# A four-layer cross-attention kernel: new program orders in two layers, and a feed-forward stage prepared beside the attention ahead of it

### Which function is being tuned?

```python
# layer 0: 32 query heads of 8, 8 key heads, keys = context
q, k, v = x @ Wq + bq, ctx @ Wk + bk, ctx @ Wv + bv
x = layernorm(softmax(q k^T / sqrt(8) + mask) v @ Wo + bo + x) * gamma + beta
# layer 1: 16 heads of 16, keys = context and the rows themselves (320)
h = concat([ctx, x])
a = softmax(masked(x @ q_w, h @ k_w) / 16) (h @ v_w) @ out_w + out_b + x
x = gelu(rmsnorm(a) @ mlp_w1 + b1) @ mlp_w2 + b2 + x          # 256 -> 1024 -> 256
# layer 2: one head
x = x + alpha * (softmax(x w_q (ctx w_k)^T / 16) (ctx w_v)) @ w_o
# layer 3: twice, 16 heads of 128, 64 keys and one bias key
x = x + attention_n(layernorm(x), ctx)                         # n = 1, 2
x = x + gelu(layernorm(x) @ w_fc1 + b_fc1) @ w_fc2 + b_fc2     # the last feed-forward stage
```

### Which lines change?

Layer 0: the shared slots (`slot0`, `tail0`) go; every engine has a list of its own, read by `steps0`. A word such as `T1` is a step and its number: unit or tile 1 of the batch of this turn, `N-2` a tile of the batch before. Steps of units count four to a batch, steps of tiles two.

```diff
-        def tail0(slot, first, after):
...
+        PER_UNIT, PER_TILE = "STVBCOEM", "HPNYXRG"
+        def steps0(order):
+            for turn in range(-3, B + 3):
+                for word in order.split():
+                    step, per = word[0], 4 if word[0] in PER_UNIT else 2 if word[0] in PER_TILE else 1
+                    n = int(word[1:]) + per * turn
+                    if 0 <= n < per * B:
+                        yield step, n // per, n % per
# TensorE: T transposes of weights, S scores, V values, B heads back, H heads turned,
# P projection, N normalized rows turned, Q queries
+            for step, i, k in steps0("T1 N-2 S4 V1 H-1 S5 P-1 B0 B1 T2 S6 V2 N-1 T3 H0 S7 V3 P0 T4 Q2 B2 V4 B3"):
# ScalarE: Q queries, C and O copies out of PSUM, E exponentials, N and H columns of rows
+            for step, i, k in steps0("Q1 O0 C1 N-2 H-1 O1 E2 C2 E3 O2 N-1 C3 H0 E4 O3 E5 C4"):
# VectorE: M maxima, H heads divided, Y sum and statistics, N normalized rows, Q low part of queries
+            for step, i, k in steps0("N-2 Q1 H-1 M4 Y-1 H0 N-1 M5 M6 Y0 M7"):
# GpSimd: M shift by the maxima, K keys, R root, G scaled rows, X bias
+            for step, i, k in steps0("R-2 G-4 K1 M2 X0 G-3 M3 R-1 M4 M5 X1"):
```

```diff
-        SLOT = ("U U V U U Q U h U q U K U U k N U n P U P U P U P U P U B0 B1 b0 U P U P U V P U P U b1 P U h "
-                "T P U P U t V P U P U W P U h J w j P U P U P U P U P U U V M h m r").split()
+        SLOT = ("U U k h K U U V U U Q U q U P U P U N U P U n P U P U B0 U P U B1 b0 U P P U V b1 U P U P P U P U T U t P U P P "
+                "U U J h h U P U V j U U W w P U U P r m V M P P h").split()
```

```diff
+        FEED = 8
+        def feed(a, i, k):
+            s = 2 * i + k - FEED
+            if not a or s < 0:
+                return []
+            out = [("N", s), ("A", s)] if s < QC else []              # normalized rows; high part of w_fc1
+            out += [("T", s - 1), ("a", s - 1)] if 1 <= s <= QC else []  # their transposes; low part of w_fc1
+            out += [("X", 0)] if s == QC else []                      # high part of the input
+            out += [("x", 0)] if s == QC + 1 else []                  # low part of the input
+            out += [("C", s - QC), ("c", s - QC)] if QC <= s < QC + 4 else []  # high, low part of w_fc2
+            return out
# TensorE, scores of a row tile
+                    for move, tile in feed(a, i, k - 3) if k >= 3 else feed(a, i - 1, k - 1):
+                        if move == "T":
+                            pe.wait_ge(AM[1]["xc"].sem, AM[1]["xc"].at(0, tile))
# TensorE, batch of the attention
                         rows_out(i, k, 0)
+                        for move, tile in feed(a, i, k):
+                            if move == "T":
+                                if k + 3 < left:
+                                    wait(A3["normed"], i, k + 3)
+                                mlp_turn(0, tile, bank=6)
                         rows_out(i, k, 1)
# TensorE, after the attention
-            pe.wait_ge(D3t["rows"].sem, attn_end(D3t["rows"], 1))
-            pe.wait_ge(A3["copied_b"].sem, attn_end(A3["copied_b"], 1))
+            pe.wait_ge(D3t["shifted_bias"].sem, attn_end(D3t["shifted_bias"], 1))
             mlp_products(1, m3)
# TensorE, mlp_products: the transposes of chunk 0 go; the waits come after the second up-product
+                        if m and i == 0 and f == 1:
+                            pe.wait_ge(D3t["rows"].sem, attn_end(D3t["rows"], 1))
+                            pe.wait_ge(A3["copied_b"].sem, attn_end(A3["copied_b"], 1))
```

More of the change, by code:

```diff
@@ L677, in heads0, with normed_turned0 @@
                 last.then_inc(E0["heads"].sem, 1)
[L679 to L682, removed]
+            def normed_turned0(i, c):
+                wait(D0t["normed"], i, c)
+                if c == 0 and i + 2 < B:
+                    wait(D0t["q_low"], i + 2)
                 for kt in range(KT):
-                    last = tr(ps[:, 7, kt * P:(kt + 1) * P], rows[:, kt * P:(kt + 1) * P], ident)
-                last.then_inc(t.sem, 1)
@@ L687, in slot0 @@
[L687 to L711, removed]
@@ new lines, in normed_turned0, with heads_turned0 @@
+                    last = tr(ps[:, 7, kt * P:(kt + 1) * P], xn0[c][:, kt * P:(kt + 1) * P], ident)
+                last.then_inc(E0["normed_turned"].sem, 1)
+            def heads_turned0(i, c):
+                wait(D0t["heads"], i, c)
+                wait(A0["normed_turned"], i, c - 1)
+                if i == c == 0:
+                    wait(D0t["q_low"], 1)
+                for kt in range(KT):
+                    last = tr(ps[:, 7, kt * P:(kt + 1) * P], ao0[:, kt * P:(kt + 1) * P], ident)
+                last.then_inc(E0["heads_turned"].sem, 1)
@@ L713, in project1, with projected0 @@
+            def projected0(i, c):
+                wait(A0["heads_turned"], i, c)
+                for kt in range(KT):
+                    last = mm(ps[:, 7, 0:D], aoT0[:, kt, :], wt(w0, W0, "wo")[:, kt, :], start=kt == 0, stop=kt == KT - 1)
+                last.then_inc(E0["projected"].sem, 1)
             def project1(i, name, bank):
@@ L736, in values_ctx1 @@
                 last.then_inc(ppe.sem, ppe.did("v1"))
[L738 to L758, removed]
+            for step, i, k in steps0("T1 N-2 S4 V1 H-1 S5 P-1 B0 B1 T2 S6 V2 N-1 T3 H0 S7 V3 P0 T4 Q2 B2 V4 B3"):
+                if step == "Q":
+                    if i == 1:
+                        wait(D0t["q_low"], 0)
+                        pe.wait_ge(dma_xT, 16)
+                    elif i:
+                        wait(D0t["sums"], i - 2, 0)
+                    queries0(i)
+                    if i == 0:
+                        keys_ctx1()
+                elif step == "S":
+                    scores0(i, k)
+                elif step == "T":
+                    if i == k == 0:
+                        wait(A1["k_ctx"], 0)
+                        pe.wait_ge(pdv.sem, pdv.now(0, "v0"))
+                    turn0(i, k)
+                elif step == "V":
+                    values0(i, k)
+                    if i == B - 1 and 1 <= k < 1 + EARLY:
+                        early1(k - 1)
+                    elif i == B - 1 and k == 1 + EARLY:
+                        values_ctx1()
+                elif step == "B":
+                    heads0(i, k)
+                elif step == "H":
+                    heads_turned0(i, k)
+                elif step == "P":
+                    projected0(i, k)
+                elif step == "N":
+                    normed_turned0(i, k)
             def unit1(i, u):
@@ L886, in _, with mlp_turn @@
                         maxima_turned1(i)
-            def mlp_turn(i, t):
+            def mlp_turn(i, t, bank=None):
                 wait(DM[1]["normed"], i, t)
-                wait(AM[1]["xc"], i, t - 2)
+                wait(AM[1]["xc"], i, t - (2 if bank is None else 1))
+                bank = 6 + t % 2 if bank is None else bank
                 for kt in range(KT):
-                    last = tr(ps[:, 6 + t % 2, kt * P:(kt + 1) * P], hnm[t % 2][:, kt * P:(kt + 1) * P], ident)
+                    last = tr(ps[:, bank, kt * P:(kt + 1) * P], hnm[t % 2][:, kt * P:(kt + 1) * P], ident)
                 last.then_inc(EM[1]["turned"].sem, 1)
@@ L1188, in _, with keys_ctx1 @@
             act.wait_ge(dma_k, 32)
[L1189 to L1199, removed]
+            def keys_ctx1():
+                act.wait_ge(dma_xT, 16)
+                wait(E1["k_ctx"], 0)
+                for mt in range(KT):
+                    last = copy(tc1[:, mt, :], ps[:, 4 + mt, :], bias=pvec("L1_bk", mt))
+                last.then_inc(A1["k_ctx"].sem, 1)
+                wait(A1["k_ctx"], 0)
+                copy(pc1[:, 0, :, :], tc1[:, :, :]).then_inc(A1["k_ctx_high"].sem, 1)
             def queries0(i):
                 wait(E0["q"], i)
+                wait(E0["scores"], i, -1)
                 for mt in range(KT):
@@ L1221, in weights0 @@
                 exp(p0[u][:, :], p0[u][:, :]).then_inc(A0["weights"].sem, 1)
[L1223 to L1252, removed]
@@ L1254, in _, with turned0 @@
-            weights0(0, 0)
-            for u in range(4):
-                slot0(0, u, first=True)
-            for i in range(1, B - 1):
-                for u in range(4):
-                    slot0(i, u)
-            for u in range(4):
-                slot0(B - 1, u, final=True)
-                if 1 <= u < 1 + EARLY:
-                    own1(u - 1, "q", 2 * u - 2)
-                    own1(u - 1, "k", 2 * u - 1)
-            for u in range(4):
-                slot0(B, u, after=True)
+            def turned0(i, u):
+                wait(E0["values"], i, u - 2)
+                for half, name in ((0, "a"), (1, "b")):
+                    wait(E0[f"turned_{name}"], i, u)
+                    last = copy(pT0[u % 2][:, 4 * half:4 * half + 4, :], ps[:, 4 + half, :].rearrange("p (k n) -> p k n", k=4))
+                last.then_inc(A0["high"].sem, 1)
```

(185 more changed lines are left out.)

157 lines of the change are left out of this document (31 added, 126 removed).

### What does the profiler show before the change?

How to read it: one execution, slowest core, us unless ns; L and a number is a source line. 1 busy time by engine, 2 the same in 40 slices (tenths; PEclk the granted TensorE clock), 3 DMA queues, 4 the chain that set the end, 5 groups by cost and what they waited for, 6 DMA issues and landing times.

```text
span 1345.6 us, 19711 instructions
## 1 busy us (share of the span) xinstructions
PE 1176.2 (87%) x7092; PEld 848.6 (63%) x7112; DVE 746.4 (55%) x1576; ACT 626.5 (47%) x1151; POOL 452.0 (34%) x435
## 2 busy tenths in 40 slices
PE   5887786798988869999899799997998999984888
PEld 3765564455554446777688467766886566763667
DVE  5666652566556542444576566654666565636443
ACT  1556463165554553554677333323775223325443
POOL 4566666242221022110444132233442233223222
PEclk8888788699998989999899899998999999997999
DMA  8000005676654010100122100000332000000000
GB/s 276 4 1 1 1 3 102 90 100 92 105 77 54 33 65 1 54 1 0 56 90 90 57 1 0 1 0 1 94 105 91 12 0 1 1 1 0 17 17 32
DMA packets 37814, 58.09 MB, mean 43 GB/s; under 512 B 13398, under 2 KB 30390, under 8 KB 35414
## 3 DMA queue, kind: packets, MB, share of 16 engines
q1 hardware_dynamic: 35510, 56.04, 18.6%
q10 hardware_dynamic: 2208, 0.79, 0.2%
HBM read 47.30 MB, written 9.27 MB: 42 GB/s over the span
## 4 chain that ended last, share of the span: by engine, by line
PE 58%; DVE 7%; ACT 2%; issue 2%; POOL 1%; DMA 0%; SPq 0%; DVEq 0%; ACTq 0%; POOLq 0%
PE ps L1103 8%; PE ps L1128 8%; PE ps L1014 7%; PE ps L907 6%; PE ps L977 4%; PE ps L1025 3%; PE ps L1035 3%; PE ps L978 2%; PE ps L804 2%; PE ps L1119 2%; PE ps L1130 1%; PE ps L1099 1%; DVE nm L1643 1%; PE ps L771 1%; PE ps L1042 1%
## 5 line engine op out<-in xcount | busy, mean ns | idle before, releaser
L1643 DVE TENSOR_REDUCE nm<-ps 128x1 f32<-128x320 f32 x256 | 115.7, 486 | 70.1 <-PE ps L771 67.2
L2146 POOL TENSOR_TENSOR p<-p,sm 128x1024 f32<-128x1024 f32 x32 | 60.9, 1902 | 221.7 <-DVE sm L1882 221.7
L1103 PE MATMUL ps<-g,hT 128*128 128x512 f32 x256 | 126.8, 619 | 0.8 <-issue 0.2
L2131 POOL TENSOR_TENSOR wl<-bun_m,wh 128x512 fp32r<-128x512 f32 x64 | 85.6, 1340 | 122.9 <-ACT wh L1175 122.8
L1128 PE MATMUL ps<-v,pT 128*128 128x256 f32 x512 | 118.9, 385 | 2.3 <-ACT pT L1175 1.5
L1128 PEld LDWEIGHTS ps<-v,pT 128*128 128x128 f32 x512 | 94.6, 190 | 21.0 <-ACT pT L1175 9.4
L1178 ACT ACTIVATE pT<-ps 128x512 f32<-128x512 f32 x160 | 85.2, 603 | 46.7 <-PE ps L785 36.2
L1175 ACT ACTIVATE pT<-ps 128x512 f32<-128x512 f32 (+1 forms) x144 | 74.1, 559 | 57.3 <-PE ps L956 26.1
L771 PE MATMUL ps<-ks,qs 97*128 97x320 bf16 x256 | 77.6, 320 | 25.2 <-DVE nm L1643 16.0
L977 PE MATMUL ps<-wb,hid_high 128*128 128x512 f32 x256 | 96.4, 414 | 0.0
L1178 ACT ACTIVATE p<-p 128x1024 f32<-128x1024 f32 (+1 forms) x64 | 68.1, 1064 | 45.0 <-DVE p L1874 36.2
(11 more groups left out here) (252 smaller groups left out, 2951.2 us busy)
## 6 DMA issues: line engine op xcount, KB each, us to landing
bun_m<-in_heads SPq DMA_DIRECT2D x32, 586.0 KB, 3.7
ks<-k_parts SPq DMA_DIRECT2D x48, 160.0 KB, 7.7
qs<-q_parts SPq DMA_DIRECT2D x48, 128.0 KB, 7.0
q_parts<-qp SPq DMA_DIRECT2D x8, 384.0 KB, 11.4
k_parts<-kp SPq DMA_DIRECT2D x8, 384.0 KB, 10.2
w<-in_w SPq DMA_DIRECT2D x2, 1024.0 KB, 7.5
xr<-in_x SPq DMA_DIRECT2D x1, 2048.0 KB, 20.6
out<-xr SPq DMA_DIRECT2D x16, 128.0 KB, 1.7
```

What stands on the lines that cost most here:

```text
L1103: mm(ps[:, 2 * t + c, :], hT[t][:, kt, :], g3[:, kt, bass.ds(b, 1), c * 512:(c + 1) * 512], start=kt == 0, stop=False)
L1643: v.tensor_reduce(nm1[i % 2][:, t, h:h + 1], ps[:, u % 2, 0:KEYS1], X, ALU.max, negate=True).then_inc(D1t["maxima"].sem, 1)
L2131: g.tensor_tensor(wl3[m % 2][:, cols], bun[m % BUNS][:, cols], wh3[m % 2][:, cols].bitcast(F32), ALU.subtract).then_inc(GH["low"].sem, 1)
```

### What were the times without the change?

| | before |
|---|---|
| median of three runs | 1352.55 us |
| profiled execution | 1347.39 us, span 1345.6 us |
| TensorE products busy | 1176.2 us, 87% of the span |
| TensorE weight loads busy | 848.6 us, 63% |
| VectorE / ScalarE / GpSimd busy | 746.4 / 626.5 / 452.0 us |
| mean granted TensorE clock | 0.94 |
| layer 0, about | 30 to 210 us |
| layer 1, attention, about | 270 to 497 us |
| second attention of layer 3, row tiles, about | 1045 to 1210 us |
| last feed-forward stage | 1210 us to the end |

### Faster or slower?

The kernel now needs 4.2% less time.

The changed kernel takes 1295.81 us, the median of four runs (1291.19 to 1297.73), against 1351.63 us before, now of four runs too: a ratio of 0.9582, with a 95% interval of 0.9554 to 0.9609. That is 55.8 us less, where about 30 were forecast.

What follows compares the result with a forecast made beforehand. TensorE was taken as busiest, not full in the first layer, tied to other engines by program order. 1352.5 - 13.5 (last feed-forward stage) - 14 (first layer) - 3 (second layer) = 1322 us, between 1304 and 1339 in eight cases of ten.

Steps and rivals of the forecast that it cites:

- the first layer: First layer, about 30 to 210 us: more distance between producer and consumer removes two fifths of 34 us idle, 14 us.
- the second: Second layer: units and pieces reshuffled with the same work; 3 us gained of about 17 us idle over eight batches.
- the last feed-forward stage: Last feed-forward stage: first chunk's up-products 17.4 us shorter, like the second chunk's; attention pays for moved work; net about 13.5 us.
- The rival: First and second layer: new order lets one in-order engine block another, 20 us in all, about 1359 us; chance slower 0.09.

### Why was the prediction wrong in size and right in direction?

Forecast were 1322 us, between 1304 and 1339; the kernel takes 1295.8 us, 55.8 us less than before. The forecast was a sum of three gains: 14 us in the first layer, 3 in the second and 13.5 in the last feed-forward stage. The direction held, the first and the last of the three came out near, and the second was a tenth of what it should have been.

**Main cause: the second layer's order.** The new order alone, in the kernel before, took 30.7 us off (1351.1 to 1320.4 us, ratio 0.9780, interval 0.9750 to 0.9809); taken back in the changed kernel it cost 25.4 us (1295.8 to 1321.2). The failed step is this term's size: the prediction counted about 17 us of TensorE's idle time in this layer's eight batches and gave the new order 3 us of them, without a reason for so small a share. The 17 us were low as well: the trace of before has 3.10 us of idle time in a batch (29.51 us, 26.41 of them busy), which makes 24.8 us for eight. And the new order took nearly all of it, not a sixth: 0.24 us a batch are left. Three things more were outside the idle time, or beside the batches:

- A batch of the second layer fell from 29.51 to 25.25 us, both at full clock. Only 2.86 us of these 4.26 are idle time of TensorE (3.10 to 0.24 us). The other 1.4 us were counted as busy (26.41 to 25.03 us for the same products). The single product is as long as it was: the scores of a unit (128 rows, one head) are shown 0.30 us long in both orders, 304 and 303 ns in the mean. But the next product can start 0.14 us behind them, so a short wait is hidden under the product ahead of it. 0.84 us went when VectorE's maxima, which every unit's scores feed, were made cheaper (26.41 to 25.57 us). The Trainium skill (Perfetto Trace Analysis, Identifying the Most-Contended Engine) says that matmul busy time is not a good measure of how close a kernel is to its limit; this trace agrees, with 1.4 us of 26.4.
- The layer's ramp, from its first unit to its first output projection, shrank from 71.9 to 63.2 us.
- In three of the five batches measured the old order had a granted clock of 0.94, that is a part of the time at 1.2 GHz instead of 2.4, and a batch of the same steps took 30.91 us instead of 29.51. The new order had 1.00 in all five. The Trainium skill (TensorE: Matmul & The Clock Gate, HAM oscillation) describes a kernel whose waits for DMA between products bring the clock down to half again and again. Whether TensorE's waits for VectorE did it here is open: with the longest of them gone (1.38 us a batch) the old order had 1.00 in all four batches measured, but with the waits in place it had 1.00 in its first two batches too, and with maxima and exponentials both cheaper it kept a wait of 1.21 us a batch and had 1.00 in all three measured.

In the two profiled executions the layer, from its first unit to its last output projection, is 30.3 us shorter (250.7 to 220.4 us): 8.7 us at the ramp and 23.3 us in the five batches up to the sixth projection, less 1.8 us in the rest.

**What makes a batch shorter.** The total of VectorE's and ScalarE's work does not set its length: with both cut, to 13.2 and 13.5 us of a 28.15 us batch, the old order kept 2.6 us of TensorE's idle time. A larger part lies in where TensorE's own work stands. The old order had only products that hang on VectorE and ScalarE to offer while VectorE worked through the sums behind the output projection, and TensorE waited 1.38 us. With a projection of 1.9 us that needs nobody moved there, and the transposes of the divided heads a little later, the idle time fell from 3.10 to 1.54 us, the batch to 27.95 us, and the whole kernel by 0.74% (0.46 to 1.03%), 11.9 us. The first move is worth 1.38 us of this; of the second's 0.66 us, 0.48 came back as a wait one product earlier. VectorE's pace counts as well: with the maxima over half of their columns a batch took 28.39 us, and one run of the kernel 1333.9 us, 17.3 us less. How the rest of the 4.26 us divides was not measured.

**First layer: the term came out near, partly by luck.** 14 us were forecast, from two fifths of 34 us of idle time. The new lists of this layer were not run alone. Without the second layer's order the changed kernel is 29.9 us under the one before; 14.1 us of that belong to the last stage (below), which leaves about 16 us; 55.8 less 30.7 and 14.1 leaves 11; and in the two profiled executions the second layer starts only 6.2 us earlier (238.50 to 232.32 us). Two things work against each other in it. The new lists do more than was forecast while they run: the last batch's queries start at 148.71 instead of 169.78 us, 21 us earlier. And a part is lost at the end of the layer, which the prediction had not looked at: 64 products for the next layer's context stand ahead of the last projections, and VectorE waits 22.1 us for one. With the products moved behind, this wait was 10.8 us, the second layer began at 220.07 instead of 232.32 us, and the kernel took 1287.3 us, 8.5 us less by the medians of runs that overlap.

**Last feed-forward stage: right.** 17.4 us less up to the end of the first chunk's up-products, 4 us more in the attention, 13.5 us net were forecast. From the attention's last long products to there it is 21.0 instead of 37.9 us, 16.9 us less; the attention, from its first long score product to those, is 164.3 instead of 161.6 us, 2.7 us more. Net 14.1 us, read from the two traces; this part was not run alone.

**3.1 us more ahead of the head weights, which are not the change's.** Between the last up-products of the first feed-forward stage and the first split weights of the heads (602.25 to 643.48 us before, 565.54 to 609.84 us after) the changed kernel takes 3.1 us longer with the same work. The last stretch of it, of the kernel before:

```profile
635.00:643.50 8.50, 5.00 (x25) 2.75 (x23) 4.45 (x17) 4.15 (x12) 1.54 (x6) 0.89 0.00 1
```

And of the changed one:

```profile
598.30:609.85 11.55, 8.38 (x25) 4.50 (x23) 4.70 (x17) 4.15 (x12) 1.53 (x6) 0.53 0.00 1
```

The same 25 products, at 0.89 of the clock and at 0.53. With the 64 context products later, and the same program here, the changed kernel had the short stretch again, 41.2 us from 554.89 to 596.12:

```profile
587.60:596.12 8.52, 5.04 (x26) 2.80 (x24) 4.44 (x17) 4.12 (x12) 1.52 (x5) 0.90 0.00 1
```

And the kernel before with cheaper maxima and exponentials had the long one, 44.4 us (587.65 to 632.03). Why the clock differs there was not found.

**The rival.** The prediction's way to be slower, an engine in program order that blocks another and costs 20 us, did not happen in the batches. The one place where it does is the end of the first layer, with 12.2 us up to the start of the second.

### What carries over to other kernels?

Where in-order engines hand small pieces to one another, look in the chain and in the order of time for the places where the fullest engine waits right behind a chain of another, and put work that needs nobody there; two such moves in a list of 79 were worth 0.7%. Price a new order by the waits that it takes away, batch by batch, and not by a small share of the idle time. Nor is the idle time of the fullest engine the bound of such a gain: short waits also hide under the shown length of the product ahead, in the ramp and in the clock. And when a stage is made faster, look at what stands at its end.

### What was unexpected of the hardware?

The same program of the first layer ran at a granted clock of 1.00 from 60 to 120 us in the changed kernel with the second layer's old order, and at 0.94 and 0.89 in the changed kernel, which differs from it only in what the second layer does later: 18.7 us a batch against 19.5 to 21.4, and the last batch's queries at 140.20 against 148.71 us. The cause is open. A term of a few microseconds in a stage that is not quite full can't be read from one profile.
